# Attention scores from fp32 operands: u kept in fp32, its half-precision split left out

### What is the reference?

```python
def proj(W):                                  # 8 heads, D = E = 64
    y = jnp.einsum('ble,fe->blf', x, W)       # x: the layer-normalised tokens
    return y.reshape(B, L, H, D).transpose(0, 2, 1, 3)
q, k, v = (proj(Wq), proj(Wk), proj(Wv))
scores = jnp.einsum('bhld,bhmd->bhlm', q, k) * E ** (-0.5)
attn = jax.nn.softmax(scores, axis=-1)
attn = jnp.where(causal, attn, NEG_BIAS)
attn = jax.nn.softmax(attn, axis=-1)
out = jnp.einsum('bhlm,bhmd->bhld', attn, v)
```

### What was edited?

ScalarE's copy writes u as fp32 into an fp32 tile, on all 128 partitions, and u_lo_step is gone, with the semaphores of the hand-over. The two halves of the partitions then both hold the whole of u, so g16 is scaled by a further 0.5. The scores are one fp32 matmul for each block of queries, u with xf_a, in place of two in half precision with xh_a and xl_a. xf_a gets a second buffer, since it now lives as long as xh_a; a buffer of the last stage (ysum) moves into vt's space, which is free by then.

```diff
@@ -20,7 +20,7 @@
 
 ORD_PE = "SVbDUNBCdPEcT"
 ORD_ACT = "etuxHbhNvcCdBD"
-ORD_DVE = "mrNubcCsdBD"
+ORD_DVE = "mrNbcCsdBD"
 
 
 class Chain:
@@ -135,11 +135,11 @@
         sq_a = sb("sq_a", [128, 2 * L])
         st_a = sb("st_a", [LB, 4])
         sth_a = sb("sth_a", [LB, 2, 4], F16)
-        xf_a = sb("xf_a", [128, 2 * L])
+        xf_a = [sb(f"xf_a{i}", [128, 2 * L]) for i in range(2)]
         xh_a = [sb(f"xh_a{i}", [128, 2 * L], F16) for i in range(2)]
         xl_a = [sb(f"xl_a{i}", [128, 2 * L], F16) for i in range(2)]
         vt = [sb(f"vt{i}", [LB, 4, HEADS * E]) for i in range(2)]
-        us = [sb(f"us{i}", [128, 2 * L], F16) for i in range(2)]
+        us = [sb(f"us{i}", [128, 2 * L]) for i in range(2)]
         e1 = [sb(f"e1{i}", [LB, 2, L]) for i in range(NA)]
         nmax = [sb(f"nmax{i}", [LB, 2]) for i in range(NA)]
         sums = [sb(f"sums{i}", [LB, 2, 2]) for i in range(NA)]
@@ -216,7 +216,7 @@
         dst = [sb(f"dst{i}", [TILE, 1], U32) for i in range(NB2)]
         CB = 8
         yin = [raw[0:LB, 1024 * i:1024 * i + 2 * CB * E].rearrange("p (c b e) -> p c b e", c=2, e=E) for i in range(2)]
-        ysum = [sb(f"ysum{i}", [LB, CB, E]) for i in range(2)]
+        ysum = [vt[0][:, i, :].rearrange("p (b e) -> p b e", e=E) for i in range(2)]
         yfin = [raw2[0:LB, CB * E * i:CB * E * i + CB * E].rearrange("p (b e) -> p b e", e=E) for i in range(2)]
 
 
@@ -229,7 +229,7 @@
         a_vs, a_rs, b_vs, b_rs = sem("a_vs"), sem("a_rs"), sem("b_vs"), sem("b_rs")
         a_rb, a_cs, b_rb, b_cs = sem("a_rb"), sem("a_cs"), sem("b_rb"), sem("b_cs")
         a_cen, a_var, a_x = sem("a_cen"), sem("a_var"), sem("a_x")
-        v_mm, v_evac, u_mm, u_hi, u_lo = sem("v_mm"), sem("v_evac"), sem("u_mm"), sem("u_hi"), sem("u_lo")
+        v_mm, v_evac, u_mm, u_out = sem("v_mm"), sem("v_evac"), sem("u_mm"), sem("u_out")
         s_mm, max_done, e1_done, mask_done, r_done = sem("s_mm"), sem("max_done"), sem("e1_done"), sem("mask_done"), sem("r_done")
         e2_done, p2_done, t_mm, t_evac, pv_mm = sem("e2_done"), sem("p2_done"), sem("t_mm"), sem("t_evac"), sem("pv_mm")
         c_cen, c_var, c_x, c_self, c_vs, c_rs, c_rb, c_cs = sem("c_cen"), sem("c_var"), sem("c_x"), sem("c_self"), sem("c_vs"), sem("c_rs"), sem("c_rb"), sem("c_cs")
@@ -687,21 +687,19 @@
 
                 if h == 0:
                     pe.wait_ge(a_x, n + 1)
-                shared(u_lo, "u")
+                shared(u_out, "u")
                 mm(ps_u[:, 0:2 * L], g16[:, h, :], xh_a[q][:], start=True, stop=False)
                 mm(ps_u[:, 0:2 * L], g16[:, h, :], xl_a[q][:], start=False, stop=True).then_inc(u_mm, 1)
                 last["u"] = HEADS * n + h + 1
 
             def s_step(n, k, q):
                 h, img = k // 2, k % 2
-                pe.wait_ge(u_lo, HEADS * n + h + 1)
+                pe.wait_ge(u_out, HEADS * n + h + 1)
                 if k >= 2 or not first_pairs(n, 1):
                     pe.wait_ge(e1_done, SUB * n + k - 1)
                 u, sl = us[h % 2], slice(img * L, img * L + L)
                 for b in range(2):
-                    uu = u[:, img * L + LB * b:img * L + LB * b + LB]
-                    mm(ps_s[k % 2][0:LB, L * b:L * b + L], uu, xh_a[q][:, sl], start=True, stop=False)
-                    end = mm(ps_s[k % 2][0:LB, L * b:L * b + L], uu, xl_a[q][:, sl], start=False, stop=True)
+                    end = mm(ps_s[k % 2][0:LB, L * b:L * b + L], u[:, img * L + LB * b:img * L + LB * b + LB], xf_a[q][:, sl], start=True, stop=True)
                 end.then_inc(s_mm, 1)
 
             def t_step(n, k):
@@ -944,7 +942,7 @@
 
             for g in range(2):
                 act.wait_ge(g_mm, g + 1)
-                copy(g16[:, 4 * g:4 * g + 4, :].rearrange("p h i -> p (h i)"), ps_s[g][:], E ** -0.5).then_inc(g_hi, 1)
+                copy(g16[:, 4 * g:4 * g + 4, :].rearrange("p h i -> p (h i)"), ps_s[g][:], 0.5 * E ** -0.5).then_inc(g_hi, 1)
             act.wait_ge(g_mm, 3)
             copy(v16[:], ps_u[:], SC_V).then_inc(g_hi, 1)
             act.wait_ge(consts, CONSTS)
@@ -956,7 +954,7 @@
                     act.activation(sq_a[:], ps_b[1][:, 0:2 * L], ACT.Square)
                     if not first_pairs(n, 1):
                         act.wait_ge(a_x, n)
-                    copy(xf_a[:], ps_b[1][:, 0:2 * L]).then_inc(a_cs, 1)
+                    copy(xf_a[q][:], ps_b[1][:, 0:2 * L]).then_inc(a_cs, 1)
                 if step == 1:
                     act.wait_ge(a_var, n + 1)
                     act.activation(st_a[:], ps_b[1][0:LB, 2 * L:2 * L + 4], ACT.Identity, bias=eps[0:LB, 0:1]).then_inc(a_vs, 1)
@@ -980,9 +978,9 @@
                     act.wait_ge(hb_used, n)
                 copy(h_b[:], ps_o[:, 0:L]).then_inc(hb_ready, 1)
 
-            def u_hi_step(n, h):
+            def u_step(n, h):
                 act.wait_ge(u_mm, HEADS * n + h + 1)
-                copy(us[h % 2][:], ps_u[:, 0:2 * L]).then_inc(u_hi, 1)
+                copy(us[h % 2][:], ps_u[:, 0:2 * L]).then_inc(u_out, 1)
 
             def exp1(n, k):
                 act.wait_ge(max_done, SUB * n + k + 1)
@@ -1080,7 +1078,7 @@
                         elif op == "x":
                             exp2(n, at - 1)
                         elif op == "u" and at % 2 == 0:
-                            u_hi_step(n, (at + 2) // 2)
+                            u_step(n, (at + 2) // 2)
                         elif op == "v":
                             v_out(n, at + 1, q)
                         elif op == "t":
@@ -1184,7 +1182,7 @@
             for g in range(2):
                 dve.wait_ge(g_hi, g + 1)
                 d = g16[64:128, 4 * g:4 * g + 4, :].rearrange("p h i -> p (h i)")
-                dve.scalar_tensor_tensor(d, ps_s[g][64:128, :], E ** -0.5, d, ALU.mult, ALU.subtract).then_inc(g_lo, 1)
+                dve.scalar_tensor_tensor(d, ps_s[g][64:128, :], 0.5 * E ** -0.5, d, ALU.mult, ALU.subtract).then_inc(g_lo, 1)
             dve.wait_ge(g_hi, 3)
             dve.scalar_tensor_tensor(v16[64:128], ps_u[64:128], SC_V, v16[64:128], ALU.mult, ALU.subtract).then_inc(g_lo, 1)
             dve.wait_ge(w_rest, 32)
@@ -1199,11 +1197,6 @@
                 own(dve.memset(xT[i][E:E + 1, :], 1.0))
             XS, B, C = Chain(dve, x_self, X_LINKS), Chain(dve, b_self, B_LINKS), Chain(dve, c_self, C_LINKS)
 
-            def u_lo_step(n, h):
-                dve.wait_ge(u_hi, HEADS * n + h + 1)
-                u = us[h % 2]
-                dve.tensor_tensor(u[64:128], ps_u[64:128, 0:2 * L], u[64:128], ALU.subtract).then_inc(u_lo, 1)
-
             def max_step(n, k):
                 dve.wait_ge(s_mm, SUB * n + k + 1)
                 dve.tensor_reduce(nmax[k % NA][:], ps_s[k % 2][0:LB, 0:2 * L].rearrange("p (b m) -> p b m", b=2), AX, ALU.max,
@@ -1267,7 +1260,7 @@
 
             def start_a(n, q):
                 XS.start(n)
-                normal(XS, ps_b[1], a_cs, a_rb, xf_a, xh_a[q], xl_a[q], n + 1, a_x)
+                normal(XS, ps_b[1], a_cs, a_rb, xf_a[q], xh_a[q], xl_a[q], n + 1, a_x)
 
             def stage_b(n, j):
                 X, Y = ps_b
@@ -1364,7 +1357,7 @@
             def round_(r, parity):
                 for k in range(SUB):
                     for op in ORD_DVE:
-                        first, to = {"m": (-1, 14), "r": (0, 17), "s": (2, 17), "u": (-2, 12), "N": (LN_AT[2], LN_AT[2])}.get(
+                        first, to = {"m": (-1, 14), "r": (0, 17), "s": (2, 17), "N": (LN_AT[2], LN_AT[2])}.get(
                             op, (B_FROM, B_FROM + len(PARTS_B) - 1) if op in "bcd" else (C_FROM, C_FROM + len(PARTS_C) - 1))
                         x = due(r, parity, k, first, to)
                         if x is None:
@@ -1376,8 +1369,6 @@
                             recip_step(n, at)
                         elif op == "s":
                             scale_step(n, at - 2)
-                        elif op == "u" and at % 2 == 0:
-                            u_lo_step(n, (at + 2) // 2)
                         elif op == "N":
                             start_a(n, q)
                         elif op in "bcd" and "bcd".index(op) < len(PARTS_B[at - B_FROM]):
```

### What did one profiled run look like?

The page is one execution under the profiler, slowest core; times in us unless marked ns, Lnnn a source line. Parts: engine busy times, 40 slices in busy tenths (PEclk is TensorE's granted clock), DMA queues, the critical chain, the costliest instruction groups (busy, mean ns, idle before and its releaser), DMA issues.

```text
span 2227.1 us, 57416 instructions
## 1 busy us (share of the span) xinstructions
PE 1828.3 (82%) x15478; PEld 1355.9 (61%) x15478; DVE 1578.0 (71%) x5038; ACT 1481.7 (67%) x6061; POOL 1185.5 (53%) x1995
## 2 busy tenths in 40 slices
PE   2579999898998999998999999899988628777870
PEld 2356666666666666665666666666666317777870
DVE  1367888888888888887888888888888424444443
ACT  0488888888888888887888888888887102222220
POOL 3333555555555555555555555555533326777771
PEclk9698999999999999999999998989999658878775
DMA  7853544445544555544444554444301165445446
GB/s 100 95 62 82 89 80 77 77 78 85 89 78 81 99 93 80 85 77 77 77 77 82 87 84 77 83 79 84 72 35 34 36 57 132 125 124 128 124 97 173
DMA packets 240084, 192.36 MB, mean 86 GB/s; under 512 B 89151, under 2 KB 220368, under 8 KB 239840
## 3 DMA queue, kind: packets, MB, share of 16 engines
q1 hardware_dynamic: 180576, 149.24, 40.1%
q10 hardware_dynamic: 42624, 27.05, 5.0%
q0 software_dynamic: 16640, 13.13, 2.6%
HBM read 170.41 MB, written 21.08 MB: 86 GB/s over the span
## 4 chain that ended last, share of the span: by engine, by line
PE 38%; DVE 21%; ACT 17%; issue 11%; DMA 6%; ACTq 3%; SPq 3%; POOL 1%; POOLq 0%; DVEq 0%
ACT e L992 6%; PE ps_o L727 4%; ACT p L1002 4%; DVE us L1205 3%; PE ps_b L914 3%; PE ps_t L713 3%; DVE nmax L1209 3%; ACTq L1115 2%; DVE p L1227 2%; PE ps_o L627 2%; PE ps_s L703 2%; ACT us L943 2%; ACT pt L943 2%; DVE hid L1300 2%; PE ps_s L704 1%
## 5 line engine op out<-in xcount | busy, mean ns | idle before, releaser
L498 POOL TENSOR_SCALAR_AFFINE_SELECT e<-e 98x196 f32<-98x196 f32 x512 | 192.8, 377 | 514.2 <-ACT e L992 509.1
L992 ACT ACTIVATE e<-ps_s,nmax 98x196 f32<-98x196 f32 x1024 | 444.4, 465 | 32.7 <-DVE nmax L1209 31.4
L1002 ACT ACTIVATE p<-e,rins 98x98 f32<-98x98 f32 (+1 forms) x1024 | 442.9, 467 | 6.9 <-POOL e L498 6.9
L1209 DVE TENSOR_REDUCE nmax<-ps_s 98x2 f32<-98x392 f32 x512 | 287.1, 561 | 172.1 <-PE ps_s L704 168.7
L506 POOL DMA_INDIRECT rows_scratch<-rows,posi x256 | 257.1, 1004 | 112.8 <-issue 106.4
L585 POOL DMA_INDIRECT y_scratch<-yo,dst x264 | 256.6, 972 | 100.0 <-issue 58.3
L943 ACT ACTIVATE pt<-ps_t 98x294 f32<-98x294 f32 x512 | 235.7, 460 | 102.7 <-PE ps_t L713 101.0
L532 POOL COPY xpx<-xin 112x196 f32<-112x196 f32 x512 | 270.4, 571 | 48.5 <-DMA xin<-in_x 48.5
L703 PE MATMUL ps_s<-xh_a,us 128*98 128x196 f16 x1024 | 232.5, 265 | 60.4 <-DVE us L1205 60.2
L1108 ACT ACTIVATE hT<-ps_b 128x128 f32<-128x128 f32 x264 | 73.2, 277 | 294.8 <-PE ps_b L914 198.0
L1227 DVE TENSOR_TENSOR p<-p,rins 98x294 f32<-98x294 f32 x512 | 256.3, 501 | 5.7
(11 more groups left out here) (254 smaller groups left out, 4813.7 us busy)
## 6 DMA issues: line engine op xcount, KB each, us to landing
gates_b<-gate_scratch SPq DMA_DIRECT2D x128, 392.0 KB, 5.5
xin<-in_x SPq DMA_DIRECT2D x192, 196.0 KB, 10.1
xin<-in_x SPq DMA_DIRECT2D x192, 189.0 KB, 11.1
wt<-in_E1W ACTq DMA_DIRECT2D x264, 96.0 KB
xr<-rows_scratch SPq DMA_DIRECT2D x264, 33.0 KB
raw<-y_scratch SPq DMA_DIRECT2D x32, 196.0 KB
y_scratch<-yo,dst POOLq DMA_INDIRECT x264
rows_scratch<-rows,posi POOLq DMA_INDIRECT x256
```

The costliest lines, as they stand in the source:

```text
L992: last = act.activation(e1[k % NA][:, b, :], ps_s[k % 2][0:LB, L * b:L * b + L], ACT.Exp, bias=nmax[k % NA][:, b:b + 1], accum_out=sums[k ...
L1002: last = act.activation(p2[k % NA][:, LB * b:LB * b + LB * (b + 1)], e1[k % NA][:, b, 0:LB * (b + 1)], ACT.Exp, scale=rins[k % NA][:, 0, b ...
L1209: dve.tensor_reduce(nmax[k % NA][:], ps_s[k % 2][0:LB, 0:2 * L].rearrange("p (b m) -> p b m", b=2), AX, ALU.max, negate=True).then_inc(max ...
```

### How fast was the old version?

| | us |
|---|---|
| time, median of 3 runs | 2224.59 (2224.51 to 2229.19) |
| the profiled execution, its own time | 2228.88 |
| its span | 2227.1 |
| TensorE matmuls busy | 1828.3 (82%) |
| VectorE busy | 1578.0 (71%) |
| ScalarE busy | 1481.7 (67%) |
| GpSimd busy | 1185.5 (53%) |
| VectorE's split of u (L1205), 256 times, busy | 145.9 |
| ScalarE's copy of u (L943), 1,000 us of the loop, 155 times, busy | 83.6 |
| share of the chain of waits: TensorE, VectorE, ScalarE | 38%, 21%, 17% |
| share of the chain of waits: the split L1205, ScalarE's copy of u | 3%, 2% |

### What happened to the run time?

The edit saved 1.7% of the run time.

The changed kernel takes 2187.84 us (median of 4 runs, 2185.89 to 2192.01) against 2225.2 us before: the ratio is 0.9831, with a 95% interval of 0.9812 to 0.9849. It is 37 us faster, where 2,316 us was predicted. The profiled span falls from 2227.1 to 2186.1 us. The matmuls that follow the last pair (the counting ones) start at 1803.6 us before and at 1761.8 us after, so the difference arises before them, in the loop over the pairs.

The account below looks back on a forecast made before the run. The prediction took TensorE to set the loop's pace: 0.34 us more a sub-step for fp32 scores, less 0.16 us counted back, nets 0.18 us, 92 us in all, giving 2,316 us, range 2,266 to 2,390 us.

Parts of the forecast that it names:

- The price of fp32 operands: Score matmuls in the pair loop: from 0.33 to about 0.67 us a sub-step, 174 us more TensorE work over 512.
- The share of it that idle time takes: TensorE's gaps in the pair loop: at most 0.30 us a sub-step; 0.16 counted back, including the removed wait.
- What the split cost: VectorE's split in the pair loop: 146 us of its work, and TensorE waiting 0.11 us a sub-step before the scores.
- The clock: TensorE's granted clock in the pair loop: falling under the stretch's 0.97 would add to the net cost; no size given.
- The way to the other side: ScalarE and VectorE's chain paces the loop; longer scores vanish in idle time, 3% saved, about 2,180 us; chance 5%.
- the likeliest case: TensorE paces the pair loop, so the longer scores make the kernel slower, 2,316 us; chance of slower 91%.

### Why was the prediction wrong?

The main cause of the measured gain is that VectorE's split of u, the operation that the change leaves out, no longer stands in VectorE's queue. With VectorE's step put back into the changed kernel it took 2256.0 us, not 2187.8: leaving it out is worth 68 us there. An operation of the same kind that nobody waits for, put in its place, brought 43 of them back (2231.3 us). Against the 68 us stand only 30 us for the doubled score time: the kernel before took 2254.6 us, not 2224.8, with every half-precision score matmul issued twice. The sum is 37 us to the good.

Two terms for what follows: a sub-step is the work of one head and one image, 512 in all, and a round is the 16 sub-steps of one pair of images.

Point by point:

- **The price of fp32 operands: right.** The prediction put a sub-step's scores at 0.67 us instead of 0.33, from the time between the starts of two fp32 matmuls of the centering. They take 0.67 us, 174 us of TensorE work over 512 sub-steps. Doubling the half-precision scores instead gave the same time, 2254.6 us against 2256.0 us, both with VectorE's step in place.
- **The share of it that idle time takes: the step that failed.** The prediction said "idle time never closes wholly" and counted 0.16 us of 0.34 us a sub-step back, for the removed wait and a freer VectorE together, so that 0.18 us a sub-step or 92 us would show. Idle time nearly closed: at the full clock a round without the split lasts 48.9 us with the short scores (three rounds) and 49.8 us with the long ones. Of 16 x 0.34 = 5.4 us of added work only 0.9 us shows; 4.5 us, 0.28 us a sub-step, went into the gaps. With the split in place, too, the doubled scores cost 30 us and not 174, 0.06 us a sub-step. The idle time was read well, at most 0.30 us a sub-step; discounting it by half had no row behind it. In all 0.41 us a sub-step came back, 0.28 from the gaps and 0.13 (68 us over 512) from the split, more than the 0.30 that the prediction allowed at most. TensorE alone didn't pace the loop before: it had only 38% of the chain of waits, and 60% in the changed kernel.
- **What the split cost: the size nearly right, the make-up wrong.** The prediction took the wait directly put down to the split, 35.0 us in 1,000, or 0.11 us a sub-step, and a vague rest. Leaving the split out saved 40 us with short scores (2184.5 us against 2224.8) and 68 us with long ones, 0.08 and 0.13 us a sub-step, but this comes on top of what the gaps take, not out of the same 0.16 us. Most of it is not that wait: with VectorE's load put back and no wait for it, ScalarE waited 19.3 us in 1,000 for the maxima (1.6 us in the changed kernel) and TensorE 22.9 us for the normalised tokens (10.0 us). With 8 of the 392 columns handled in that step, 170 ns, the kernel took 2202.4 us, 15 us over the changed one: the hand-over by itself is cheap. The other 25 of the 68 us come only when TensorE waits for a step of full length (30.4 us of waiting in 1,000, against 0.2 us for the short one).
- **The clock: the sign missed.** The prediction saw it only as a risk. The loop before ran at a granted clock of 0.94 on average, with stretches at the lower level, 1.2 GHz; the changed kernel at 0.98, with nearly every round at 2.4 GHz. With the split gone and short scores, three rounds at 1.00 lasted 48.9 us and six at 0.93 about 50.5 us, and the mean was 49.86 us. So running at the lower level in places goes with about 1.0 us a round, as much as the 0.9 us that the long scores cost at the full clock, and the whole times lie within each other's scatter: 2184.5 and 2187.8 us. With half of the added work the kernel was at 2177.4 us; 14 of its 28 rounds had the full clock and not 3, but that it beats the kernel with short scores is not shown clear of the scatter. How much of a slow round is the clock's doing, and how much a longer round's gaps lowering the clock, is not separated. By itself the clock does not explain the result: with long scores and the split, 26 of 28 rounds had the clock at 1.00 and the kernel was 30 us slower than before.
- **The way to the other side.** The prediction named it, with a chance of 5%: a chain through ScalarE and VectorE sets the pace, the longer scores vanish in idle time and only the split's share of the chain, 3%, is saved, about 2,180 us. The direction and the first half of the mechanism are what the runs showed, but that 2,180 lies so close to the measured 2187.8 us is partly luck. 3% of 2224.6 us is 67 us, which makes 2,158 us. The runs gave 68 us for the split, and the longer scores did not vanish wholly but cost 30 us. The row of the chain, 38% TensorE against 21% VectorE and 17% ScalarE, bore this out better than the busy shares bore out the likeliest case.

The clock's two levels are to be seen in the kernel before, in the chain of waits (start, us, instruction) with one score matmul at each:

```profile
1029.52 0.16 PE ps_s L704
...
1033.41 0.09 PE ps_s L704
```

And what TensorE did around the fall, in stretches of 5 us of the same kernel (they lie in its one longer round):

```profile
1020.00:1025.00 5.00, 4.25 (x49) 3.21 (x48) 4.77 (x25) 3.98 (x20) 2.62 (x6) 1.00 0.58 61
1025.00:1030.00 5.00, 3.10 (x23) 2.17 (x22) 4.70 (x14) 4.20 (x18) 4.06 (x7) 0.84 0.06 15
```

The columns are the stretch, its us, the busy time of TensorE's matmuls, its weight loads, VectorE, ScalarE and GpSimd, the granted clock, the DMA share and GB/s. TensorE was busy for 4.25 and then 3.10 of 5 us while VectorE was nearly always busy, and the clock fell. The same step of the chain takes 0.16 us at the lower level and 0.09 us at the upper. In an ordinary round the clock fell too, to 0.50 from 1080 to 1085 us, after a stretch in which TensorE was busy for 4.19 of 5 us. The Trainium skill, "TensorE: Matmul & The Clock Gate", section "What's actually happening", says that a clock gate sets TensorE's clock by how busy it has recently been. The trace agrees in the main: with the long scores 25 to 27 of 28 rounds had a clock of 1.00, with the short ones none (with the split) and 3 (without it), with half of the added work 14. A round's busy share alone does not tell its clock, though: the three rounds at 1.00 with short scores had TensorE's matmuls busy for only 44.2 of 48.9 us.

The Trainium skill, "Perfetto Trace Analysis", section "Identifying the Most-Contended Engine", warns that the busy share of matmuls is no good measure of how near TensorE is to its limit, since they are pipelined. The trace agrees: from short to long scores without the split, a round's matmul busy time rose by 3.9 us (44.18 to 48.05 at clock 1.00) for 5.4 us of work by the distance of starts. TensorE's 91% busy in a stretch of the loop before did not mean that it set the pace.

### What carries over to other kernels?

Take the pace from the chain of waits before the busy shares: here the busiest engine had only 38% of the chain, work added to it filled the gaps first, and the price (0.06 us a sub-step) was near the added work minus all the idle time (0.34 - 0.30), not minus half of it. An operation on an engine that works its queue in order is priced by what stands behind it in the queue, not only by who waits for its own result; an operation of about equal length that nobody waits for measures this. When two parts of a change act on the same gaps, run each alone: here +30 us and -40 us made -37 us together, not -10 us.

### What did the runs show that was not expected?

More TensorE work cost nothing in one case: with the split left out and half-precision scores, 2.7 us of repeated matmuls a round, on results that are overwritten, left the kernel at 2177.4 us against 2184.5 us (a gain within the scatter), and 14 of 28 rounds had the full clock instead of 3. And in place of one half-precision pair in each block of scores, one fp32 matmul cost just what two such pairs cost: 52.1 us a round in both, with VectorE's step in place.
